# A two-layer transformer kernel on one core: the softmax reciprocals, the LayerNorm, one K stack and the preparing block are moved

## The chip, the cores and the metric

The program runs on one core of a Trainium2 chip. Its time is the device time of one launch in microseconds (us), and smaller is better. Five engines work beside each other, each with its own queue of instructions in program order: TensorE (PE), VectorE (DVE), ScalarE (ACT), GpSimd (POOL) and SyncE (SP). They order each other by semaphores. SyncE and ScalarE issue the DMA transfers.

## The reference

There are 16 sequences of 512 tokens with 128 features. Two layers are computed on each.

```python
# layer 1
xn = layernorm(x)
qk = silu(xn @ wqk + bqk); q = qk*gamma0 + beta0; k = qk*gamma1 + beta1
v  = silu(xn @ wv + bv)
attn = causal( (1 + erf((q k^T / S + rel_pos_bias(table) - mu) / (std*sqrt2))) / 2 )
x1 = x + attn @ v + routed(xn) + relu2(xn @ up.T) @ down.T
# routed: 8 experts, the 2 best of the better group of 4, latent of 64:
#   (relu2((xn @ fc1.T) @ w1[e].T) @ w2[e].T) * score, summed, @ fc2.T
# layer 2
xn = layernorm(x1)
q, k = rope(xn @ Wq.T), rope(xn @ Wk.T); v = xn @ Wv.T      # 16 heads of 8
a = softmax(causal(q k^T / sqrt(8))) @ v @ Wo.T
f = relu(xn @ wi.T + wi_b + lora(top-1 expert)) @ wo.T + wo_b
out = x1 + a + f
```

## The kernel before, in words

**Layer 1** is the function `layer0`. A preparing block of its own comes first. It loads parameters and constants, folds `fc1` with `w1` and `w2` with `fc2` (L167, L169), makes the rows of the relative position bias with two matmuls against a one-hot table (L174, L175), scales them, writes them to DRAM and reads them back with a skewed pattern (L139, L142), and masks the result (L159). When all engines have left that block, the main block begins: it is a software pipeline of turns. In turn s the sequence s is normalised (L599 to L667), s-1 is projected and scored, and s-2 is finished.

**Layer 2** is the function `layer1`; its tiles have names that begin with l1_, which the profile shows as l_. Again each engine runs through turns, 21 of them, and a turn is divided into 20 slots k. With s the number of the turn:

- sequence s gets its LayerNorm: `bn_stats` in slot 10, `bn_aggr` in slot 11 (VectorE), `rstd` in slot 13 (GpSimd, L932 and L933), the normalised values in slots 15, 16 and 19 (L1324);
- sequence s-1 is projected. ScalarE copies q and k in slots 1 and 3, SyncE swaps neighbouring rows by DMA (L840), and GpSimd applies the rotation and splits each result into three bf16 parts (`split`, L884 to L896, slots 4 to 11). SyncE stores the parts to DRAM (L844) and reads them back as the Q stack and the K stack, with twelve loads each (L860). All of that stands in SyncE's queue in the order Q store, Q loads, K store, K loads;
- sequence s-2 has the row maxima of its scores computed: TensorE the scores (L1050, masks by L1068), VectorE the maximum (L1234 to L1239), one of 20 units in each slot from slot 2 on, the last two in slots 0 and 1 of the next turn. Slot 2 waits for the stacks of that sequence;
- sequences s-3 and s-4 have their transposed scores (L1093), exponentials (L980) and products with V (L1110: 32 matmuls in slots 2, 7, 12 and 17). The products' rows go to DRAM (L941);
- for sequence s-4, when its last rows are stored, ScalarE loads denominators and heads in slot 15 (L954, L955), VectorE takes the reciprocals in slot 17 (L1317), and ScalarE stores them in slot 18 (L959) and loads them spread over the heads' rows in slot 1 of the next turn (L966). GpSimd multiplies in slot 12 (L924), TensorE applies Wo in slot 16 (L1179), and the sequence is stored.

What sets the order is this hand-written list of slots. Each engine executes it in order, so an instruction that waits for a semaphore holds everything behind it on its engine. Layer 2 begins with constants: on VectorE the casts of identity and masks (L1213 to L1218), on GpSimd the memsets of V and `low` (L868 to L871), before the first LayerNorm.

## Time and profile before

| | |
|---|---|
| median of 3 runs | 1242.28 us (1240.97 to 1244.28) |
| the profiled execution, its own time | 1251.47 us |
| its span | 1249.4 us |
| TensorE busy, share of the span | 1095.5 us, 88% |
| VectorE busy | 768.8 us, 62% |
| ScalarE busy | 592.4 us, 47% |
| GpSimd busy | 501.7 us, 40% |
| granted clock of TensorE, mean | 0.948 |
| DMA, moved and mean rate | 88.49 MB, 71 GB/s |

The span reaches from the first to the last instruction of one execution. Busy time is what an engine spent in instructions, and the waits between them are looked up by what ended them. Shares over the whole span mix stages with different limits: layer 1 reaches to about 399 us, the fill of layer 2's pipeline to about 532 us, its full turns to about 1132 us, and then it drains.

### The profile page before, as it was taken

Reading aid. Unit: us, or ns where it says so; the run is one execution under the profiler, and the core shown is the slowest. Engines: PE = TensorE matmul, PEld = TensorE weight load, DVE = VectorE, ACT = ScalarE, POOL = GpSimd, SP = SyncE. Lnnn points to the kernel's source line nnn. Section 1 sums busy time; section 2 is a strip of 40 time slices with the busy share of each in tenths; the row PEclk is TensorE's granted clock in tenths of the full one; section 3 lists DMA queues with packets and bytes.
Section 4 is the critical chain, followed back from the end, with each engine's and each line's share of the span. In section 5 each row is a group of like instructions: output and inputs, shape, how many; then the busy total and the mean of one; then the engine's idle time right before and its main releaser. Section 6 shows DMA issues by size and latency. Waiting matters only on the chain.

```text
span 1249.4 us, 25227 instructions
## 1 busy us (share of the span) xinstructions
PE 1095.5 (88%) x10142; PEld 662.9 (53%) x10158; DVE 768.8 (62%) x1605; ACT 592.4 (47%) x818; POOL 501.7 (40%) x476
## 2 busy tenths in 40 slices
PE   2999999999996557999998999999989989987774
PEld 1576766767765324545555555554545555544332
DVE  2767778678674146766766667676666666655400
ACT  0534344344440111665665566666555656554461
POOL 0435344353343645264364265346336236230000
PEclk9999999999999767999999999999999999998876
DMA  5000000000000233333542543453353453351111
GB/s 191 18 9 18 9 18 9 10 18 10 1 1 6 58 75 86 79 100 89 126 109 84 122 110 96 119 129 105 89 113 91 110 123 96 96 114 36 45 63 53
DMA packets 83179, 88.49 MB, mean 71 GB/s; under 512 B 11495, under 2 KB 65784, under 8 KB 82936
## 3 DMA queue, kind: packets, MB, share of 16 engines
q1 hardware_dynamic: 63912, 56.86, 20.2%
q10 hardware_dynamic: 19152, 30.04, 7.5%
q8 instruction: 80, 1.31, 0.5%
q14 instruction: 35, 0.29, 0.1%
HBM read 43.28 MB, written 34.41 MB: 62 GB/s over the span
## 4 chain that ended last, share of the span: by engine, by line
PE 43%; DMA 8%; DVE 7%; issue 3%; ACT 3%; POOL 3%; SPq 0%; ACTq 0%; POOLq 0%
PE l_AVB L1110 11%; PE l_MB L1050 8%; DMA l_heads<-head_rows 6%; PE l_G L1165 5%; PE l_TB L1093 4%; PE l_X L1188 3%; PE l_MB L1068 3%; DVE l_negmax L1234 3%; PE l_TB L1068 2%; DVE l_negmax L1236 2%; ACT l_E L980 2%; PE l_G L1136 1%; PE l_G L1138 1%; PE l_X L1156 1%; PE l_X L1145 1%
## 5 line engine op out<-in xcount | busy, mean ns | idle before, releaser
L980 ACT ACTIVATE l_E<-l_TB 128x1024 f32<-128x1024 f32 x310 | 317.6, 1024 | 290.7 <-PE l_TB L1068 290.7
L1234 DVE TENSOR_REDUCE l_negmax<-l_MB 128x2 f32<-128x1024 f32 x124 | 151.1, 1218 | 115.1 <-PE l_MB L1068 115.1
L1050 PE MATMUL l_MB<-l_K,l_Q 48*128 48x512 bf16 x992 | 124.3, 309 | 69.0 <-DVE l_negmax L1234 36.0
L1236 DVE TENSOR_REDUCE l_negmax<-l_MB 128x2 f32<-128x768 f32 x124 | 118.7, 958 | 91.1 <-PE l_MB L1068 91.1
L1110 PE MATMUL l_AVB<-l_E,l_V 128*16 128x512 f32 (+3 forms) x2048 | 162.7, 462 | 2.9 <-ACT l_E L980 2.9
L908 POOL TENSOR_SCALAR l_mparts<-l_negmax 128x64 bf16<-128x64 f32 x16 | 6.2, 388 | 349.0 <-DVE l_negmax L1239 349.0
L1050 PEld LDWEIGHTS l_MB<-l_K,l_Q 48*128 48x128 bf16 x992 | 33.9, 94 | 199.0 <-DVE l_negmax L1234 66.0
L1093 PE MATMUL l_TB<-l_Q,l_K 51*128 51x512 bf16 x992 | 122.1, 304 | 8.1 <-ACT l_E L980 8.1
L1110 PEld LDWEIGHTS l_AVB<-l_E,l_V 128*16 128x16 f32 x2048 | 55.4, 100 | 97.1 <-issue 77.0
L884 POOL TENSOR_TENSOR l_rope<-l_rope,consts_sb 128x1024 f32<-128x1024 f32 x32 | 75.3, 2352 | 64.9 <-DMA l_rope<-l_rope 64.9
L1068 PE MATMUL l_MB<-l_mask_qk,l_identb 64*128 64x128 bf16 x620 | 95.1, 231 | 0.0
L1068 PE MATMUL l_TB<-l_mask_kq,l_identb 64*128 64x64 bf16 x620 | 94.8, 231 | 0.0
L268 POOL TENSOR_TENSOR l_rh<-l_rw,l_rr 128x512 f32<-128x512 f32 x64 | 80.9, 1277 | 32.5 <-DVE l_rw L566 32.5
L1068 PE MATMUL l_MB<-l_mask_qk_swap,l_ident_swap 64*128 64x128 bf16 x620 | 92.5, 231 | 0.0
L1068 PE MATMUL l_TB<-l_mask_kq_swap,l_ident_swap 64*128 64x64 bf16 x620 | 92.2, 231 | 0.0
L1239 DVE TENSOR_REDUCE l_negmax<-l_MB 128x4 f32<-128x1024 f32 x62 | 75.8, 1223 | 9.9 <-PE l_MB L1068 9.4
L1188 PE MATMUL l_X<-params_sb,l_hid 128*128 128x128 f32 x512 | 81.1, 300 | 0.3
L1165 PE MATMUL l_G<-l_xnT,params_sb 128*128 128x512 f32 x128 | 73.3, 657 | 0.0
L1188 PEld LDWEIGHTS l_X<-params_sb,l_hid 128*128 128x128 f32 x512 | 68.3, 204 | 8.9 <-issue 6.8
L423 PE MATMUL Y<-l_w2f,l_rh 128*128 128x128 f32 x512 | 69.1, 278 | 4.3 <-POOL l_rh L268 3.3
L275 POOL TENSOR_SCALAR l_rstd<-l_mv 128x4 f32<-128x4 f32 x16 | 3.7, 229 | 160.0 <-DVE l_mv L605 160.0
L419 PE MATMUL Y<-l_params,l_hs 128*128 128x128 f32 x512 | 67.6, 274 | 0.0
(180 smaller groups left out, 2272.3 us busy)
## 6 DMA issues: line engine op xcount, KB each, us to landing
head_rows<-l_avs ACTq DMA_DIRECT2D x64, 256.0 KB, 2.1
qk_parts<-l_parts SPq DMA_DIRECT2D x32, 384.0 KB, 4.4
l_Q<-qk_parts SPq DMA_DIRECT2D x192, 64.0 KB
l_K<-qk_parts SPq DMA_DIRECT2D x192, 64.0 KB
l_rope<-l_rope SPq DMA_DIRECT2D x64, 128.0 KB, 2.0
resid<-x SPq DMA_DIRECT2D x16, 256.0 KB, 2.8
l_heads<-head_rows ACTq DMA_DIRECT2D x16, 256.0 KB, 6.4
l_normed<-recip_rows ACTq DMA_DIRECT2D x16, 256.0 KB, 3.3
```

The source lines that it names most:

```text
L268: nc.gpsimd.tensor_tensor(rh[:, c, :], rw[:, c % 2, :], rr[:, b.par, c, :], ALU.mult).then_inc(rh_ok, 1)
L884: tt(x, x, cst1.tile[:, 0:2 * S], ALU.mult).then_inc(rope_ok, 1)
L980: nc.scalar.activation(E[:, buf, 1024 * n:1024 * n + 1024], banks[:, :, :].rearrange("p b c -> p (b c)"), ACT.Exp, scale=SCALE).then_inc(e ...
L1050: pe.matmul(banks[:, h % 2, lo:lo + w], Q[rows, m.par, g, qt * P:w], K[rows, m.par, g, 0:w], start=i < 2, stop=False, skip_group_check=True)
L1068: mm = pe.matmul(out, ident[lanes, :], rhs, start=False, stop=half == 1, skip_group_check=True)
L1093: pe.matmul(banks[:, h % 2, lo:lo + w], K[rows, t.par, g, kb * P:(kb + 1) * P], Q[rows, t.par, g, kb * P:S], start=i < 2, stop=False, skip ...
L1110: mm = pe.matmul(AVB[32 * h:32 * h + VW, kb * P:S], V[:, t.par, kb, 4 * q + h, :], E[:, buf, c:c + w], start=(kb == 0), stop=(kb == NT - 1))
L1165: pe.matmul(G[c % 2][:, :], prm("wi")[:, c * P:(c + 1) * P], xnT[:, :], start=True, stop=False)
L1188: mm = pe.matmul(X[:, i * P:(i + 1) * P], hid[:, c, i * P:(i + 1) * P], prm("wof")[:, c * D:(c + 1) * D], start=(c == 0), stop=(c == NC - 1))
L1234: last = red(negmax[:, m.par, 3, h:h + 2], banks[:, :, :], AX.X, ALU.max, negate=True)
L1236: red(negmax[:, m.par, 2, h:h + 2], banks[:, :, 0:384], AX.X, ALU.max, negate=True)
L1239: last = red(negmax[:, m.par, 1, 4 * j:4 * j + 4].rearrange("p (h b) -> p b h", b=2), banks[:, :, :].rearrange("p b (h n) -> p b h n", n=2 ...
```

## The change

Four things are moved.

- The preparing block of layer 1 is gone. Its steps stand in the first turns of the main block: x of sequence 0 is the first transfer of SyncE, the constants follow it in two pieces, and ScalarE's parameter load is cut in three with the projection's weights first. The table matmuls stand before the first transposes, the folds behind the first projection, and VectorE's casts and copies of the folded weights in front of the first gating. GpSimd masks the bias behind its first `kT`.
- In layer 2 the reciprocals of a sequence are taken in slot 2 of the next turn. The heads are loaded in slot 14, the reciprocals stored in slot 4 of the next turn and loaded spread in its slot 6.
- The LayerNorm of sequence s moves to slots 2 and 3 of VectorE and to slot 3 of GpSimd, ahead of the splits. The constants of layer 2 are made at the head of turn 1 and no longer ahead of turn 0.
- The K stack of sequence 0 is stored and loaded by ScalarE's queue, in turn 2 behind its copy of the next k; in that turn TensorE projects that k ahead of the first maxima. ScalarE's copies of q and k wait for their own side's split alone.

```diff
             def turn(sp, s, on):
+                if s.i == 1:
+                    lo = atc["sel"][0]
+                    sp.dma_start(cst_t[0:BUCKETS, 0:lo], cst0_d[0:BUCKETS, 0:lo]).then_inc(hot_in, 16)
+                    sp.dma_start(cst_t[:, lo:wc], cst0_d[:, lo:wc]).then_inc(cst0_in, 16)
+                if s.i == 2:
+                    skewed_bias(sp)
...
+            fold, rest = at0["fc1"][0], at0["down"][0]
+            act.dma_start(cst.tile[:, :], cst.dram).then_inc(first_in, 16)
+            act.dma_start(prm_t[:, 0:fold], prm0_d[:, 0:fold]).then_inc(first_in, 16)
+            act.dma_start(prm_t[0:LAT, fold:rest], prm0_d[0:LAT, fold:rest]).then_inc(fold_in, 16)
+            act.dma_start(prm_t[:, rest:w0], prm0_d[:, rest:w0]).then_inc(rest_in, 16)
...
+                    if a.i == 0:
+                        folded(pe)
                     hidden(a, 1)
...
+                if s.i == 1:
+                    constants_made(pool)
                 if on[3]:
                     split_max(t)
                 for k in range(4 * UN):
+                    if k == 3 and on[0]:
+                        pool.wait_ge(set_ok, 1)
+                        pool.wait_ge(ln_chain.sem, 2 * (s.i + 1))
...
                     if k in SPLIT_AT and on[1]:
                         split(a, *SPLIT_AT[k])
...
-                    if k == 15 and on[4]:
+                    if k == 14 and on[4]:
                         load_heads(u)
-                    if k == 18 and on[4]:
-                        store_recip(u)
-                    if k == 1 and on[5]:
+                    if k == 4 and on[5]:
+                        store_recip(v)
+                    if k == 6 and on[5]:
                         load_recip(v)
...
-                        if past(part_chain.steps * a.i):
-                            act.wait_ge(part_chain.sem, part_chain.steps * a.i)
+                        if past(a.i):
+                            act.wait_ge(part_chain.sem, part_chain.steps * (a.i - 1) + 3 * (side + 1))
                         nc.scalar.activation(rope[:, side, 0, :], G[side][:, :], ACT.Copy).then_inc(raw_ok, 1)
+                        if a.i == side == 1:
+
+                            store_parts(act, s.back(2), 1)
+                            load_stack(act, s.back(2), 1)
...
+                    if s.i == 2 and k == SHIFT:
+                        general(3, a, m, t, v, on)
...
-            NORMALISED_AT = {15: (0, 1), 16: (2,), 19: (3,)}
+            NORMALISED_AT = {15: (0, 1), 16: (2,), 18: (3,)}
...
-                    if k == 10 and on[0]:
+                    if k == 2 and on[0]:
...
-                    if k == 11 and on[0]:
+                    if k == 3 and on[0]:
...
-                    if k == 17 and on[4]:
-                        dve.wait_ge(o_in, 32 * (u.i + 1))
+                    if k == 2 and on[5]:
+                        dve.wait_ge(o_in, 32 * (v.i + 1))
```

The first place is VectorE in slots 16 to 18 of a full turn before, where `l_negmax` is a row maximum, `l_xn` the normalised sequence and `l_recip` the reciprocals.

```order
L1239 TENSOR_REDUCE l_negmax<-l_MB 128x2x2
L1324 TENSOR_SCALAR l_xn<-resid,l_mv,l_rstd 128x128
L1234 TENSOR_REDUCE l_negmax<-l_MB 128x2
L1317 RECIPROCAL l_recip<-l_denom 128x64
L1332 TENSOR_TENSOR resid<-resid,l_G 128x512
L1234 TENSOR_REDUCE l_negmax<-l_MB 128x2
```

The reciprocal stood between the maxima of slots 17 and 18. The second fence is VectorE in slots 1 to 4 of the same turn of the changed program, where `l_st` and `l_mv` are the LayerNorm's statistics.

```order
L1280 TENSOR_REDUCE l_negmax<-l_MB 128x2x2
L1275 TENSOR_REDUCE l_negmax<-l_MB 128x2
L1346 BN_STATS l_st<-resid 128x6 x4
L1360 RECIPROCAL l_recip<-l_denom 128x64
L1275 TENSOR_REDUCE l_negmax<-l_MB 128x2
L1352 BN_AGGR l_mv<-l_st 128x2 x4
L1277 TENSOR_REDUCE l_negmax<-l_MB 128x2
```

Statistics and reciprocal now stand behind the maximum of slot 2, and the aggregation behind that of slot 3. The next fence is GpSimd at the start of layer 2 before, where `l_V` and `l_low` are constants, `l_rstd` belongs to the LayerNorm and `l_rope` to the split.

```order
L867 MEMSET l_halfneg 128x4
L868 MEMSET l_V 128x3072
L870 MEMSET l_V 128x192
L871 MEMSET l_low 128x512
L932 TENSOR_SCALAR l_rstd<-l_mv 128x4
L933 TENSOR_TENSOR l_rstd<-l_rstd,l_halfneg 128x4
L884 TENSOR_TENSOR l_rope<-l_rope,consts_sb 128x1024
```

This is the same place in the changed program.

```order
L894 MEMSET l_halfneg 128x4
L953 TENSOR_SCALAR l_rstd<-l_mv 128x4
L954 TENSOR_TENSOR l_rstd<-l_rstd,l_halfneg 128x4
L896 MEMSET l_V 128x3072
L898 MEMSET l_V 128x192
L899 MEMSET l_low 128x512
L953 TENSOR_SCALAR l_rstd<-l_mv 128x4
L954 TENSOR_TENSOR l_rstd<-l_rstd,l_halfneg 128x4
L912 TENSOR_TENSOR l_rope<-l_rope,consts_sb 128x1024
```

The memsets moved behind the first `rstd`, and the `rstd` of sequence 1 moved ahead of the split of sequence 0. From here on each turn's `rstd` stands ahead of its splits.

## Rows read from the trace of the kernel before

**Rows 1.** Chain of waits: start us, us, engine or DMA, tile, line.

```profile
532.50 2.28 PE l_AVB L1110 x32
...
577.21 2.28 PE l_AVB L1110 x32
...
620.76 2.28 PE l_AVB L1110 x32
...
669.06 2.28 PE l_AVB L1110 x32
...
1132.27 2.28 PE l_AVB L1110 x32
...
1237.67 1.45 DMA recip_rows<-l_recip
```

**Rows 2.** Waits, 500 to 1120 us: us in total, times, longest us.

```profile
DVE l_recip L1317 <- DMA l_heads<-head_rows: 28.5, 10, 5.0
```

**Rows 3.** Timeline of a disturbed turn: start, us, engine, line, operation [idle before].

```profile
658.27 0.55 DVE L1317 RECIPROCAL l_recip<-l_denom 128x64 f32<-128x64 f32 x1 [3.97 <-DMA l_heads<-head_rows]
...
660.55 0.39 PE L1050 MATMUL l_MB<-l_K,l_Q 48*128 48x384 bf16 x4 [3.14 <-DVE l_negmax L1234]
```

**Rows 4.** Busy time by stretch: us, five engines, PEclk, DMA share, GB/s.

```profile
619.00:620.00 1.00, 0.93 (x4) 0.13 (x5) 0.83 (x1) 0.92 (x1) 0.08 (x1) 1.00 0.54 172
```

**Rows 5.** Timeline of the start of layer 1.

```profile
8.32 2.07 PE L167 MATMUL fold_ps<-l_params 64*128 64x512 f32 x2 [8.32 <-DMA consts_sb<-consts]
...
10.19 1.91 PE L169 MATMUL fold_ps<-l_params 64*128 64x128 f32 x8
...
15.97 0.68 DVE L193 COPY l_w2f<-fold_ps 128x512 f32<-128x512 f32 x1
...
21.61 26.74 SPq L253 DMA_DIRECT2D resid<-x  x5
...
24.66 0.87 DVE L599 BATCH_NORM_STATS2 l_st<-resid 128x6 f32<-128x128 f32 x4 [8.01 <-DMA resid<-x]
...
28.70 1.11 PE L493 MATMUL X<-consts_sb,l_xn 128*128 128x128 f32 x4 [14.17 <-DVE l_xn L587]
...
30.59 2.08 PE L443 MATMUL G<-l_xnT,l_params 128*128 128x512 f32 x2 [0.78 <-DVE l_xnT L667]
```

**Rows 6.** Timeline of the start of layer 2 and of its fill.

```profile
399.70 2.66 POOL L868 MEMSET l_V<- 128x3072 f32 x1
...
400.24 2.20 DVE L1213 CAST l_identb<-consts_sb 128x128 bf16<-128x128 f32 x1
...
404.95 0.87 DVE L1303 BATCH_NORM_STATS2 l_st<-resid 128x6 f32<-128x128 f32 x4
...
440.99 4.10 SPq L860 DMA_DIRECT2D l_K<-qk_parts  x12
...
452.94 0.61 PE L1050 MATMUL l_MB<-l_K,l_Q 48*128 48x512 bf16 x2 [11.88 <-DMA l_K<-qk_parts]
...
453.36 2.34 POOL L884 TENSOR_TENSOR l_rope<-l_rope,consts_sb 128x1024 f32<-128x1024 f32 x1 [17.61 <-DMA l_rope<-l_rope]
...
486.88 0.39 PE L1050 MATMUL l_MB<-l_K,l_Q 48*128 48x512 bf16 x2 [3.51 <-DMA l_K<-qk_parts]
```

**Rows 7.** Timelines of VectorE, GpSimd and SyncE in a quiet turn.

```profile
579.94 1.23 DVE L1234 TENSOR_REDUCE l_negmax<-l_MB 128x2 f32<-128x1024 f32 x1 [1.77 <-PE l_MB L1068]
582.13 0.96 DVE L1236 TENSOR_REDUCE l_negmax<-l_MB 128x2 f32<-128x768 f32 x1 [0.96 <-PE l_MB L1068]
...
598.56 0.37 DVE L1309 BATCH_NORM_AGGREGATE l_mv<-l_st 128x2 f32<-128x6 f32 x4
...
581.64 2.35 POOL L884 TENSOR_TENSOR l_rope<-l_rope,consts_sb 128x1024 f32<-128x1024 f32 x1 [3.84 <-DMA l_rope<-l_rope]
...
601.48 1.04 POOL L933 TENSOR_TENSOR l_rstd<-l_rstd,l_halfneg 128x4 f32<-128x4 f32 x1
...
607.64 4.16 SPq L860 DMA_DIRECT2D l_K<-qk_parts  x12
```

More of the change, by code:

```diff
@@ L799, in value_quad_of, with store_parts, load_stack @@
             return [(u, 2, on[4]), (u, 3, on[4]), (t, 0, on[3]), (t, 1, on[3])][j]
+        def store_parts(eng, a, side):
+            eng.wait_ge(part_chain.sem, part_chain.steps * a.i + 3 * (side + 1))
+            eng.dma_start(qk_d[a.par, side].rearrange("m p n -> p m n"), parts[:, side, :, :]
+                         ).then_inc(parts_out[side], 16)
+        def load_stack(eng, a, side):
+            stack, order = ((Q, QPART), (K, KPART))[side]
+            eng.wait_ge(parts_out[side], 16 * (a.i + 1))
+            if past(UN * 4 * (a.i - 2)):
+                eng.wait_ge(t_ps, UN * 4 * (a.i - 2))
+            if past(16 * 12 * a.i):
+                eng.wait_ge(stack_in[side], 16 * 12 * a.i)
+            for slot, part in enumerate(order):
+                for half in range(2):
+                    lo = 64 * half + slot * DH
+                    rows = qk_d[a.par, side, part].rearrange("(g f d) n -> f d g n", f=2, d=DH)[half]
+                    eng.dma_start(stack[lo:lo + DH, a.par, :, :], rows).then_inc(stack_in[side], 16)
         block = ctx.enter_context(nc.Block())
@@ L918, in turn @@
                 for k in range(4 * UN):
+                    if k == 3 and on[0]:
+                        pool.wait_ge(set_ok, 1)
+                        pool.wait_ge(ln_chain.sem, 2 * (s.i + 1))
+                        pool_chain.begin(pool, s)
+                        pool_chain.step(nc.gpsimd.tensor_scalar(rstd[:, :], mv[:, :, 1], EPS, None, ALU.add))
+                        nc.gpsimd.tensor_tensor(rstd[:, :], rstd[:, :], halfneg[:, :], ALU.pow).then_inc(rstd_ok, 1)
+                        pool_chain.end()
                     if k in SPLIT_AT and on[1]:
```

222 lines of the change are left out of this document (110 added, 112 removed).

## The prediction

> **What bounds the kernel now.** I read the chain of waits first, then the waits grouped by instruction, then the timelines of one quiet and one disturbed turn, and last the start of each layer.
>
> The chain shows layer 2 (the l1_ tiles) as turns of TensorE work. Each turn has one group of value matmuls (L1110) in slot 2. These start at 532.50, 577.21, 620.76 and 669.06, and the thirteenth turn later at 1132.27 [rows 1]. The reader is to see unequal turns. From 577.21 to 620.76 is 43.55 us with hardly an idle gap on TensorE. From 620.76 to 669.06 is 48.30. If all thirteen turns took 43.55, they would need 566.2 us; they take 1132.27 - 532.50 = 599.8. So 33.6 us of this stretch are lost to something that happens in most turns and not in all.
>
> The grouped waits name it: VectorE waits 28.5 us, ten times, in front of the reciprocal L1317 for the DMA of the heads [rows 2]. The disturbed turn shows why that costs TensorE time. The reciprocal starts at 658.27 after 3.97 us of waiting, the row maximum behind it comes only then, and TensorE has been idle 3.14 us at 660.55 [rows 3]. That turn lost 4.75 (48.30 - 43.55), more than the gap; the other 1.6 I count as its after-effect. So in this stage the wait that ends last is VectorE's queue, blocked by a DMA whose result nobody needs until the next turn.
>
> The next limit lies close. At the end of the quiet turn, 619 to 620, the DMA engines are still 54% busy and TensorE is idle 0.07 (0.93 of 1.00 busy) [rows 4]. The last thing in flight is the K stack that the next maxima read. As I read it, it lands just as it is needed.
>
> **Part 1: the preparing block merged into layer 1.** Before, the first LayerNorm starts at 24.66, the first projection (L443) at 30.59 [rows 5]. Afterwards x is the first transfer of SyncE's queue. The same kind of load took 3.05 us from issue to use (21.61 to 24.66), so LayerNorm runs at about 5 to 9 us, under the parameter loads. The first parameters landed at 8.32 before [rows 5]; the first two of ScalarE's are somewhat smaller now, I take 7.5. Then come the two table matmuls (2.5 us at the same slow start, of the kind of L167 and L169), transposes and copy (30.59 - 28.70 = 1.9) [rows 5]: the projection starts near 12.1, which is 18.5 earlier. Against that stands what now lies inside the first turn: the fold matmuls, 2.07 + 1.91 us [rows 5], straight in TensorE's order behind the projection, and five casts and copies on VectorE in front of the gating, the longest of 0.68 [rows 5], some 2.4 in all. TensorE would be at full clock some 2 us earlier than before, since it starts at 7.5 and goes on. 18.5 - 4.0 - 2.4 + 1.4 (most of the warmer clock) = 13.5. The bias's round trip through DRAM starts near 11.5 and its result is needed behind all that, near 24; it is hidden. Bounds: 10 (transfers slowed by sharing, nothing hidden) and 18.5 (all the added work hidden). I take 13.5.
>
> **Part 2: the fill of layer 2.** Constants move from in front of the first LayerNorm to turn 1. LayerNorm began at 404.95, the block at 399.7 [rows 6]: 4.7 us could go. One row speaks against the whole of it. The small cast L1213 (128 columns) took 2.20 from 400.24, to 402.44, while GpSimd's memset of V ran from 399.70 for 2.66, to 402.36 [rows 6]: VectorE was held until the memset ended. In the new order GpSimd issues that memset right behind the first rstd, in the very moment VectorE starts the four normalisations. I take them to be held for 2.7 us, so 2.0 remain; bounds 4.7 and 1.1 (all three memsets in the way).
>
> The Trainium skill (SBUF — State Buffer, section on the two separate sides) says that VectorE and GpSimd share one port pair as an exclusive lock, and that a VectorE operation in a two-port mode waits for the whole GpSimd instruction. The row of L1213 agrees. By that rule the hold is the full 2.66; without it the fill gains those 2.7 us back.
>
> K stack of sequence 0: before, its issue starts at 440.99 and TensorE has it at 452.94 [rows 6], having queued on SyncE behind the Q stack. On ScalarE's queue the store can go out at once (its wait is over when K's split ends) and the twelve loads some 2.4 us sooner than 440.99 less the shift. Bounds: 0 and 4 us. The Trainium skill (DMA: Bandwidth & Descriptors, section on issuing engines) says that DMAs of all issuing engines interleave on the same 16 engines, so that a second issuer saves only the issuing time. By it this gain would be near 0, and the sum 2.4 smaller.
>
> What undoes most of it is the order on GpSimd. The rstd of the next sequence (slot 3) now stands in front of the splits (slot 4), and its input comes from VectorE, where the LayerNorm stands behind the row maximum of slot 2, and that waits for this same K stack. So in turn 2 the split of sequence 1 starts at K's landing + 0.5 + two maxima of 1.22 + LayerNorm 0.87 and 0.37 + rstd 1.3 [rows 6, 7], 5.5, with the gaps between them 5.8, where before it started at 453.36, 0.4 after it [rows 6], because its swaps lay behind K in the queue. Turn 3's maxima need the K stack of sequence 1, 33.5 us after that split (453.36 to 486.88) [rows 6]. Gain at turn 3: 2.0 + 2.4 - 5.3 = -0.9. Without the hold it is +1.8. Sequences 2 and 3 have 4 us or more to spare. TensorE then waits some 10 us instead of 3.5 before turn 3, and whether its slow stretch afterwards gets shorter or longer I leave at 0, bounds -3 and +5.
>
> **Part 3: the steady turns.** The reciprocal goes to the next turn's slot 2, about 12 us after the heads have landed; its 0.55 [rows 3], and LayerNorm's 0.87 [rows 6], must fit there. In the quiet turn VectorE waits 1.77 in front of slot 3's maximum and 0.96 in front of slot 4's [rows 7]: 0.55 + 0.87 = 1.42 fit in the first, 0.37 in the second. So the whole wait of VectorE goes and nothing is paid for it: 33.6 us. ScalarE stores the reciprocals in slot 4 and waits for the store in slot 6, some 4 us later; in the drain such a store took 1.45 [rows 1]. If it took 6, TensorE would wait 1 to 2 us.
>
> What is late next is the K stack. The split L884 starts at 581.64, 4.4 after the turn's mark 577.21, when its swap has landed [rows 7]. Now it waits for slot 3's maximum (579.94 + 1.23), 0.37 and rstd, 1.3 with its addition of EPS (1.04 for the power alone) [rows 7]: near 582.9, that is 1.3 later. From split to K landed is 38.2 in this turn (581.64 to about 619.9; K's issue starts at 607.64) [rows 4, 7], and 33.5 in the fill. The stack must land some 0.75 before the next mark, since slot 2's maxima stand ahead of its values. 5.7 + 38.2 + 0.75 = 44.7 against 43.55: 1.15 lost; with 33.5 nothing. VectorE's removed wait also means less time for DMA in every turn. Between the ends I take 0.45 a turn, 13 x 0.45 = 6. Bounds 0 and 15. Part 3: 33.6 - 6 = 27.6.
>
> The drain: the last heads, reciprocal, load, product, output projection form the same chain, 0.
>
> **Sum.** 13.5 - 0.9 + 27.6 = 40.2 off the profiled execution, whose time is 1251.47 (span 1249.4): 1211.3. That execution stands 9.2 above the median 1242.28. I take the saving as the same there: 1202.
>
> **Rivals.** First, the K stack becomes the bound in every turn: each turn takes 44.7, 15 are lost instead of 6, and a fast turn packs DMA more densely, up to another 5. Time 1211 to 1216. For it: the landing at 620 with nothing to spare. Against: the chain of 33.5.
>
> Second, more is gained: no late K stack (6), no hold by the memset (2.7), a shorter slow stretch (up to 5): 1188 to 1194. For it: only one turn shows the tight landing exactly.
>
> Third, slower than before: the loop GpSimd rstd, split, parts, K stack, maxima, VectorE, rstd closes on itself and sets the turn. To cost more than all gains it must make a turn (33.6 + 12.6) / 13 = 3.55 longer than 43.55, so the way from split to K landed must be over 47.1 - 6.5 = 40.6 in every turn. From that point it decides; at 41.5 the time is 1254. The longest I can show is 38.2.
>
> Fourth, the change doesn't do what it says at the start: x and the first parameters, now in one crowd of transfers, come no sooner than 12, and part 1 gives 6: 1210.
>
> **How the numbers follow.** Forecast 0.62 with its own range 1195 to 1209; K stack bound 0.16; more gained 0.10; weak start 0.08; slower 0.03; 0.01 for gains cancelled to within 0.3% (3.7 us, about what a measurement of this kernel can tell from no change). Range 1190 to 1216, which leaves out the slower case and the tails. Faster 0.96, same 0.01, slower 0.03.
>
> **What would show it.** The wait of the reciprocal for the heads gone from the grouped waits. Marks of slot 2 at 43.6 to 44.5, the granted clock 1.00 in those turns. The split L912 of the new kernel starting 5.7 after each mark, right behind rstd. In the fill, GpSimd's first split of sequence 1 some 6 after the first maxima, and a TensorE wait near 10 us for K before turn 3. The normalisations of sequence 0 stretched beside the memset. The first projection near 12. Wrong it would be if TensorE waits for K in most turns by over 1 us, if ScalarE is blocked in slot 6, or if the projection starts after 17.

## The result, and the profile after

The changed kernel takes 1222.80 us (median of 4 runs, 1217.64 to 1224.36) against 1241.62 of the kernel before on the same chip (median of 4, 1240.40 to 1244.28): ratio 0.9838, 95% interval 0.9804 to 0.9872. Some executions of one kernel run slower than the others; the ratios here and below compare fast executions alone and the medians are over all, so a ratio is not the quotient of two medians. The prediction was 1202 with a range of 1190 to 1216. The direction was right; about half of the gain did not come. A second set of runs on another chip gave 1223.50 (median of 6) and the ratio 0.9788, interval 0.9736 to 0.9840.

The profiled execution after has a span of 1221.9 (before 1249.4) and took 1223.7 (before 1251.47). Its value groups in slot 2 (now L1145), from the chain of waits (start us, us, engine, tile, line), answer to [rows 1]:

```profile
520.92 2.28 PE l_AVB L1145 x32
...
564.74 2.28 PE l_AVB L1145 x32
...
609.42 2.28 PE l_AVB L1145 x32
...
1100.22 2.28 PE l_AVB L1145 x32
```

Thirteen turns take 1100.22 - 520.92 = 579.3, 44.56 each; before 599.8. The gain there is 20.5. The first mark is 11.6 earlier than before, and from the last mark to the end it is 121.7 where before it was 117.1. 11.6 + 20.5 - 4.6 = 27.5, the difference of the spans.

The waits of the steady stretch, 520 to 1100, answer to [rows 2] (engine, tile, line, what it waited for: us in total, times, longest):

```profile
PEld l_X L1223 <- ACT l_hid L1054: 10.1, 26, 1.7
ACT l_hid L1054 <- DMA head_rows<-l_avs: 9.5, 7, 2.3
...
ACT l_hid L1054 <- issue: 4.7, 6, 0.8
...
PE l_X L1223 <- ACT l_hid L1054: 3.9, 6, 1.5
```

The reciprocal (now L1360) has no row left here: 28.5 us of waiting are gone. In their place stands a wait that was not there before. The relus of the FFN's hidden layer (tile `l_hid`, ScalarE, L1054; "hid relus" below) come late, and TensorE's FFN matmuls (L1223) wait for them. The timeline of ScalarE in one slot 14 shows what stands ahead of the relus (start, us, engine or its DMA queue, line, operation; the last row is TensorE's):

```profile
591.32 1.02 ACT L1011 ACTIVATE l_E<-l_TB 128x1024 f32<-128x1024 f32 x1 [0.45 <-PE l_TB L1103]
591.33 0.33 ACTq L972 DMA_DIRECT2D head_rows<-l_avs  x1
591.83 1.05 ACTq L985 DMA_DIRECT2D l_denom<-head_rows  x1
592.91 0.62 ACTq L986 DMA_DIRECT2D l_heads<-head_rows  x1
593.63 1.27 ACT L1054 ACTIVATE l_hid<-l_G,params_sb 128x512 f32<-128x512 f32 x2 [1.29 <-DMA head_rows<-l_avs]
...
594.37 1.07 PE L1223 MATMUL l_X<-params_sb,l_hid 128*128 128x128 f32 x4 [0.50 <-ACT l_hid L1054]
```

The exponential ends at 592.34. The relus start at 593.63, because load_heads, moved from slot 15 to slot 14, is written ahead of them: its wait for the head rows stored in slot 11 and its two DMA issues (L985, L986) stand in ScalarE's queue. In this turn the wait was over at 591.83, while the exponential still ran, and the issues alone made the delay. (The L972 shown is slot 14's own store, for which the load does not wait.) From slot 12's value group to slot 17's it now takes 11.3 to 12.3 us in twelve turns and 14.7 in one; before it was 10.6 in the first turns and 10.9 in the others wherever the reciprocal did not wait.

The starts of the two layers answer to [rows 5, 6]:

```profile
4.49 0.87 DVE L619 BATCH_NORM_STATS2 l_st<-resid 128x6 f32<-128x128 f32 x4 [4.49 <-DMA resid<-x]
...
10.99 2.08 PE L430 MATMUL G<-l_xnT,l_params 128*128 128x512 f32 x2 [0.78 <-DVE l_xnT L693]
...
12.99 2.07 PE L354 MATMUL Y<-l_params 64*128 64x512 f32 x2
...
14.86 1.91 PE L356 MATMUL BC<-l_params 64*128 64x128 f32 x8
...
24.84 1.98 PE L374 MATMUL G<-l_xnT,l_w1f 128*128 128x512 f32 x4
...
31.75 1.13 PE L430 MATMUL G<-l_xnT,l_params 128*128 128x512 f32 x2 [0.20 <-DVE l_xnT L693]
...
389.57 2.66 POOL L896 MEMSET l_V<- 128x3072 f32 x1
389.65 3.65 DVE L1367 TENSOR_SCALAR l_xn<-resid,l_mv,l_rstd 128x128 f32<-128x128 f32 x4 [1.55 <-POOL l_rstd L954]
...
436.60 0.61 PE L1085 MATMUL l_MB<-l_K,l_Q 48*128 48x512 bf16 x2 [21.23 <-DMA l_K<-qk_parts]
...
442.44 2.34 POOL L912 TENSOR_TENSOR l_rope<-l_rope,consts_sb 128x1024 f32<-128x1024 f32 x1
```

The first projection is at 10.99 (before 30.59), with the two folds behind it as foreseen. The rows at 24.84 (the routed part's first matmuls with the folded weights) and 31.75 (the projection of sequence 1) stood before at these times:

```profile
40.61 1.98 PE L389 MATMUL G<-l_xnT,l_w1f 128*128 128x512 f32 x4
...
46.82 1.13 PE L443 MATMUL G<-l_xnT,l_params 128*128 128x512 f32 x2 [0.20 <-DVE l_xnT L667]
```

So the gain is 19.6 at the first projection, 15.8 at the routed matmuls and 15.1 at the second projection. The four normalisations of sequence 0 take 3.65 with the memset beside them. The split of sequence 1 comes 5.84 after the first maxima.

### The profile page after: what moved, and what is told of

Same layout as the page of the kernel before. It is cut to its first block, busy times and chain, and to the rows that moved or that the text cites. A ratio compares the mean times of both kernels' runs of the same rounds, so it can differ in the third digit from the quotient of the medians.

```text
span 1221.9 us, 25243 instructions
## 1 busy us (share of the span) xinstructions
PE 1099.6 (90%) x10158; PEld 661.0 (54%) x10158; DVE 777.7 (64%) x1605; ACT 593.5 (49%) x818; POOL 502.2 (41%) x476
## 4 chain that ended last, share of the span: by engine, by line
PE 47%; DVE 6%; DMA 6%; POOL 3%; ACT 3%; issue 2%; ACTq 1%; SPq 0%; POOLq 0%; DVEq 0%
PE l_AVB L1145 13%; PE l_MB L1085 8%; PE l_TB L1128 5%; PE l_G L1200 4%; PE l_X L1223 4%; PE l_MB L1103 3%; DMA head_rows<-l_avs 3%; PE l_TB L1103 3%; DVE l_negmax L1275 2%; DVE l_negmax L1277 2%; ACT l_E L1011 1%; PE l_G L1214 1%; PE l_G L1171 1%; PE l_G L1173 1%; PE l_X L1191 1%
## 5 line engine op out<-in xcount | busy, mean ns | idle before, releaser
L1145 PE MATMUL l_AVB<-l_E,l_V 128*16 128x512 f32 (+3 forms) x2048 | 163.9, 464 | 3.0 <-ACT l_E L1011 2.9
L1145 PEld LDWEIGHTS l_AVB<-l_E,l_V 128*16 128x16 f32 x2048 | 55.5, 101 | 98.2 <-issue 78.1
L1223 PE MATMUL l_X<-params_sb,l_hid 128*128 128x128 f32 x512 | 82.7, 291 | 5.6 <-ACT l_hid L1054 3.9
L1223 PEld LDWEIGHTS l_X<-params_sb,l_hid 128*128 128x128 f32 x512 | 65.4, 191 | 18.3 <-ACT l_hid L1054 11.0
```

Of the source, the lines that this page charges most:

```text
L1145: mm = pe.matmul(AVB[32 * h:32 * h + VW, kb * P:S], V[:, t.par, kb, 4 * q + h, :], E[:, buf, c:c + w], start=(kb == 0), stop=(kb == NT - 1))
L1223: mm = pe.matmul(X[:, i * P:(i + 1) * P], hid[:, c, i * P:(i + 1) * P], prm("wof")[:, c * D:(c + 1) * D], start=(c == 0), stop=(c == NC - 1))
```

## The experiments

"Thirteen turns" is always the time between the same two marks, "first values" the start of the first value group, "drain" the time from the last of the marks to the end, each in the run's one profiled execution. The kernel before was run beside each set, each on another chip: its median was 1245.20 beside part1_alone, recip_alone, load15 and load14b, 1251.92 beside before_again and the three runs whose names begin with l15_, 1254.34 beside after_again, wait14_issue15, rstd_turn2 and combined, and 1249.12 beside recip_load14 and rstd2_memset.

| kernel | median us | ratio, 95% interval | first values | thirteen turns | drain |
|---|---|---|---|---|---|
| before | 1241.62 | 1 | 510.86 | 599.8 | 117.1 |
| before_again | 1254.21 | 1.0007 (0.9956-1.0059) | 513.76 | 598.5 | 119.3 |
| after | 1222.80 | 0.9838 (0.9804-0.9872) | 499.28 | 579.3 | 121.7 |
| after_again | 1223.50 | 0.9788 (0.9736-0.9840) | 501.84 | 578.3 | 114.6 |
| part1_alone | 1227.60 | 0.9859 (0.9752-0.9967) | 498.98 | 591.4 | 115.4 |
| recip_alone | 1215.45 | 0.9780 (0.9713-0.9847) | 511.71 | 565.6 | 118.3 |
| recip_load14 | 1237.87 | 0.9876 (0.9837-0.9915) | 512.38 | 590.9 | 115.2 |
| load15 | 1205.94 | 0.9702 (0.9637-0.9767) | 500.57 | 564.3 | 116.3 |
| load14b | 1209.47 | 0.9738 (0.9659-0.9817) | 502.65 | 566.2 | 115.8 |
| wait14_issue15 | 1209.82 | 0.9680 (0.9635-0.9724) | 501.37 | 566.3 | 116.1 |
| l15_memset_late | 1204.79 | 0.9673 (0.9589-0.9757) | 501.98 | 565.4 | 116.5 |
| l15_kstack_sp | 1205.55 | 0.9658 (0.9580-0.9735) | 496.75 | 564.3 | 112.7 |
| l15_rstd13 | 1199.76 | 0.9620 (0.9552-0.9689) | 496.49 | 567.0 | 114.1 |
| rstd_turn2 | 1197.33 | 0.9572 (0.9531-0.9613) | 486.59 | 566.8 | 115.8 |
| combined | 1201.12 | 0.9585 (0.9543-0.9627) | 494.65 | 565.8 | 117.9 |
| rstd2_memset | 1192.84 | 0.9543 (0.9515-0.9571) | 489.16 | 565.4 | 115.1 |

**load15: the load of the heads back in slot 15.**

```diff
-                    if k == 14 and on[4]:
+                    if k == 15 and on[4]:
                         load_heads(u)
```

> The changed kernel with one number changed: load_heads is called in slot 15 of ScalarE again, not in slot 14. Theory T (ScalarE's queue: in slot 14 the wait for the head_rows store and the DMA issues of the load stand ahead of the two hid relus, and TensorE's FFN matmuls of slot 15 wait for them): the stretch from slot 12's to slot 17's value matmuls falls from 11.6 to 12.3 us (once 14.7) back to about 10.9, a turn from 44.56 to about 43.5, so 9 to 14 us less in thirteen turns; the relus' waits for head_rows (9.5) and for issue (4.7) are gone. Time 1209 to 1214. Rival R (the turns are longer because the DMA engines are more densely used; where the load stands does not matter): the turns stay at 44.3 to 44.8 and the time within 2 us of 1222.8.

Measured: turns of 564.3 / 13 = 43.40, median 1205.94. Theory T held, and the turns are a little shorter than its 43.5, the time lower than its 1209 to 1214. Rival R, density of DMA, fell. The second profiled execution of the changed kernel has 578.3, so the load's place costs 14.0 to 15.0. The same slot of ScalarE:

```profile
591.93 1.02 ACT L1011 ACTIVATE l_E<-l_TB 128x1024 f32<-128x1024 f32 x1 [0.45 <-PE l_TB L1103]
591.94 0.33 ACTq L972 DMA_DIRECT2D head_rows<-l_avs  x1
592.86 1.26 ACT L1054 ACTIVATE l_hid<-l_G,params_sb 128x512 f32<-128x512 f32 x2
594.00 1.03 ACT L1011 ACTIVATE l_E<-l_TB 128x1024 f32<-128x1024 f32 x1
594.02 0.53 ACTq L985 DMA_DIRECT2D l_denom<-head_rows  x1
594.58 0.62 ACTq L986 DMA_DIRECT2D l_heads<-head_rows  x1
```

The relus follow the exponential at once. The two issues, 0.53 and 0.62, now begin while the next exponential runs (594.00 to 595.03), and ScalarE would have been idle behind it anyway.

**load14b: slot 14, but behind the relus.**

```diff
-                    if k == 14 and on[4]:
-                        load_heads(u)
...
                         nc.scalar.activation(hid[:, c, :], G[c % 2][:, :], ACT.Relu, bias=prm("wi_b")[:, c:c + 1]
                                              ).then_inc(hid_ok, 1)
+                    if k == 14 and on[4]:
+                        load_heads(u)
```

> The changed kernel with load_heads kept in slot 14, but written behind the two hid relus of that slot. Theory T (what hurts is that the load's wait and issues stand ahead of the relus): as with slot 15, turns of about 43.5 us, time 1209 to 1214; ScalarE then waits for the store in front of slot 15's exponential instead, at most some 1 us in some turns. Rival T2 (what hurts is that ScalarE waits for the slot 11 store at all so early; whatever stands behind it, relu or exponential, makes TensorE late): gain half of it or less, turns 44.0 to 44.6, time 1216 to 1223. Rival R (density of DMA): nothing changes.

Measured: 566.2 for the thirteen turns, median 1209.47. So it is the order inside the slot, not the slot: most of the 15.0 us (579.3 - 564.3) is back. T2, by which half or less would return, fell. Most turns are 0.07 longer than with slot 15, two of them by 0.4 and 0.6. The kernels of this table with the load in slot 15 and the moved LayerNorm lie between 564.3 and 567.0, so the rest of 1.9 is no difference that these runs can tell.

**wait14_issue15: the wait ahead of the relus, the issues one slot later.**

```diff
                     if k == 14 and on[4]:
+                        for r in range(2):
+                            act.wait_ge(o_out[r], 16 * 2 * (u.i + 1))
+                    if k == 15 and on[4]:
                         load_heads(u)
```

> The changed kernel, with load_heads split in two: in slot 14 ScalarE still waits for both halves of the head_rows stores ahead of the relus, but the two DMA issues of the load stand in slot 15. Theory W (it is the wait for the store of slot 11 that makes the relus late): the turns stay near 44.3 or longer, time 1216 to 1222. Rival I (it is the 1.1 us of issuing two DMAs ahead of the relus): the turns fall to 43.5, time 1204 to 1209. If both have a part, the turns lie between: the grouped waits of the changed kernel have 9.5 us for the store and 4.7 for issue, so I expect a third of the loss to go: turns of 44.2, time 1215.

Measured: 566.3, median 1209.82. The wait alone costs at most 2.0 of the 15.0; I had expected two thirds of the loss to stay. One of its two waits that reach the relus (0.80 of 1.3 us together):

```profile
594.55 0.69 ACT L1057 ACTIVATE l_hid<-l_G,params_sb 128x512 f32<-128x512 f32 x1 [0.80 <-DMA head_rows<-l_avs]
...
594.83 0.53 ACTq L985 DMA_DIRECT2D l_denom<-head_rows  x1
...
595.39 0.71 ACTq L986 DMA_DIRECT2D l_heads<-head_rows  x1
```

In the changed kernel the row "ACT l_hid <- DMA head_rows: 9.5" had made the wait look like the larger part. It puts a whole stretch down to the releaser that came last, and the issues inside the stretch are not counted as busy. The start of L985 tells when the wait for the stored rows was over. In ten of the thirteen turns it comes 0.4 to 0.6 us behind the start of the exponential ahead of it, so no late store held it. In three it comes 1.2, 0.9 and 2.0 behind. The last of them:

```profile
1079.86 1.02 ACT L1011 ACTIVATE l_E<-l_TB 128x1024 f32<-128x1024 f32 x1 [0.45 <-PE l_TB L1103]
...
1081.88 0.53 ACTq L985 DMA_DIRECT2D l_denom<-head_rows  x1
1082.44 0.63 ACTq L986 DMA_DIRECT2D l_heads<-head_rows  x1
1083.18 1.27 ACT L1054 ACTIVATE l_hid<-l_G,params_sb 128x512 f32<-128x512 f32 x2 [2.29 <-DMA head_rows<-l_avs]
```

So the 14.2 us of ScalarE's idle time ahead of the relus (9.5 + 4.7) are, read turn by turn: 0.77 of plain issuing in each turn, 10.0; issues of L985 that took longer than 0.53 (up to 1.21), 1.6; and late stores in three turns, 2.6. Of these 2.6 only 1.2 reach past the end of the exponential, which agrees with the 1.3 that the wait shows when it stands alone. The rest counts only because the two issues behind a late wait no longer begin under the exponential. No kernel ran with the issues and without the wait, so the share of the issues is read off the trace and not shown by a run.

**recip_alone and recip_load14: the same move on the kernel before.** Only the reciprocal's handling is changed; the second kernel also has load_heads in slot 14.

```diff
-                    if k == 18 and on[4]:
-                        store_recip(u)
-                    if k == 1 and on[5]:
-                        load_recip(v)
+                    if k == 4 and on[5]:
+                        store_recip(v)
+                    if k == 6 and on[5]:
+                        load_recip(v)
...
-                    if k == 17 and on[4]:
-                        dve.wait_ge(o_in, 32 * (u.i + 1))
+                    if k == 2 and on[5]:
+                        dve.wait_ge(o_in, 32 * (v.i + 1))
...
                         nc.vector.reciprocal(recip[:, :], denom[:, :]).then_inc(rec_ok, 1)
```

> The kernel before with the reciprocal's move alone: reciprocal in VectorE's slot 2 of the next turn, store_recip in slot 4, load_recip in slot 6, load_heads left in slot 15; preparing block, K stack and LayerNorm as before. Theory T: the wait of the reciprocal for the heads is gone and nothing comes in its place, turns of 43.5 to 43.7 us from the fifth turn's mark on, 33 us less than the profiled execution of before; against the median of before some 9 less than that, if that execution was an unlucky one: time 1214 to 1220. Rival R (denser turns run into the DMA engines): turns of 44.3 or more, time 1225 to 1232. Rival D (the drain grows by the recip's place alone): the drain from the last steady mark to the end is 4 to 5 us longer here too.

> The kernel before with the reciprocal's move and load_heads in slot 14, everything else as before (LayerNorm in slots 10 and 11, preparing block, K stack). Theory (the moved load alone costs the turns; it needs neither the moved LayerNorm nor the merged block): slot 12 to 17 takes 11.6 to 12.4 us instead of 10.9, thirteen turns near 580 us instead of 565.6, time 1228 to 1231 against 1215.45 with slot 15. Rival (the relus are only late because GpSimd's and VectorE's new order shifts something else into that slot): turns of 43.5 to 43.8, time 1215 to 1219.

Measured: 565.6 (43.51 a turn) and 1215.45; with slot 14 590.9 and 1237.87. The reciprocal's move is worth 599.8 - 565.6 = 34.2, and nothing in the other engines takes it back. (The old layer 2 takes 591.4 in part1_alone; against that it is 25.8.) The expected time held, and rival D fell: the drain is 118.3, against 117.1 and 119.3 before. The moved load by itself costs 25.3 there, more than in the full change and more than expected (turns near 580, time 1228 to 1231). In four of its turns the load's first issue starts 1.4 to 2.2 us behind the start of the exponential; the changed kernel has one such turn. ScalarE in one of the worst turns of recip_load14:

```profile
610.32 0.53 ACTq L954 DMA_DIRECT2D l_denom<-head_rows  x1
610.88 1.04 ACTq L955 DMA_DIRECT2D l_heads<-head_rows  x1
612.03 1.27 ACT L1019 ACTIVATE l_hid<-l_G,params_sb 128x512 f32<-128x512 f32 x2 [2.88 <-DMA head_rows<-l_avs]
```

Here the store is the cause, and not a long issue: L954 starts 2.2 behind the start of the exponential (608.12). Why the store lands later with the old order, I did not settle.

**part1_alone: the preparing block merged, layer 2 as before.** (layer1() is that of the kernel before, word for word.)

> The kernel before with the preparing block merged into layer 1 and nothing else; layer 2 is word for word that of before. Theory: layer 2 starts 13.4 us earlier and runs as before, time 1228 to 1230. Rival: the start of layer 1 gains, but the later clock or the loads of layer 2's parameters give part of it back: gain under 11, time above 1231.

Measured: first values 498.98, 11.9 earlier than in the first profiled execution of the kernel before and 14.8 earlier than in the second (513.76); median 1227.60 with a wide interval. The value of the merged block stands at 12 to 15. Its thirteen turns take 591.4, although layer 2 is that of the kernel before with 599.8 and 598.5: the turns of one program vary by 8 us between executions. Its fill gives the reference for part 2. The first maxima and the split of sequence 1:

```profile
440.37 0.61 PE L1076 MATMUL l_MB<-l_K,l_Q 48*128 48x512 bf16 x2 [13.40 <-DMA l_K<-qk_parts]
440.71 2.34 POOL L910 TENSOR_TENSOR l_rope<-l_rope,consts_sb 128x1024 f32<-128x1024 f32 x1 [18.43 <-DMA l_rope<-l_rope]
```

Against 436.60 and 442.44 after: the maxima are 3.8 earlier with the change, the split 1.7 later. From the start of layer 2 to the first split of sequence 0 it is 16.5 here (386.30 to 402.81) and 14.2 after (386.48 to 400.66): the moved constants gain 2.3, where 2.0 was said.

**l15_rstd13: the rstd pair behind the splits.** (On load15; the whole pair with its waits is taken out of slot 3 and stands in slot 13, below the splits, in every turn.)

```diff
-                    if k == 3 and on[0]:
-                        pool.wait_ge(set_ok, 1)
...
+                    if k == 13 and on[0]:
+                        pool.wait_ge(set_ok, 1)
+                        pool.wait_ge(ln_chain.sem, 2 * (s.i + 1))
```

> The changed kernel with load_heads in slot 15, and the rstd pair of GpSimd back in slot 13, behind the splits (LayerNorm's statistics stay in slots 2 and 3). Compared with the same kernel without the second edit. Theory C (the coupling of the prediction: in turn 2 the rstd in front of the splits holds the split of sequence 1 until 5.5 to 5.9 us after the first maxima): the split of sequence 1 starts within 1 us of the first maxima instead of 5.87 after them, the idle gap of TensorE before turn 3 (5.93 there) is gone or under 2, and layer 2's first values come 3 to 5.5 us earlier; time 1200.5 to 1203. Rival C2 (the swaps of sequence 1 on SyncE's queue or TensorE's order in turn 2 bind right behind it): the split starts earlier, the first values under 2 us earlier, time 1204 to 1206.

Measured: the split of sequence 1 at 429.97, well before the first maxima at 442.58, first values at 496.49 (load15: 500.57), median 1199.76. Theory C held at the first values, with 4.1 us; the split came much earlier than its "within 1 us of the first maxima". But the first maxima are 5.0 later than in load15. There the K store of sequence 0 left ScalarE's queue at 417.08, here at 428.31: it stands behind the copy of sequence 1's K side, and that copy now waits for the late rstd of turn 1. So the change's two edits depend on each other.

**l15_kstack_sp: the K stack of sequence 0 back on SyncE.** (On load15; the `if a.i:` on SyncE and the two calls on ScalarE are undone.)

> The changed kernel with load_heads in slot 15, and the K stack of sequence 0 back on SyncE's queue behind the Q stack. Theory K (the second queue saves next to nothing, because the transfers of both queues share the 16 DMA engines; from the split of sequence 0 to the first maxima it is 37.53 us in both the merged block alone and the full change): the way from that split to the first maxima stays at 37.5 within 0.7 us and the time within 1.5 of 1205.9. Rival K2 (the queue was worth the 2.4 us of the prediction, and something else in the new order ate it): first maxima 2 to 3 us later, time 1208.

Measured: from the split of sequence 0 to the first maxima 34.9 us (load15 37.5, part1_alone 37.5, the changed kernel 35.9), median 1205.55 against 1205.94. The 37.5 within 0.7 that I expected was missed, to the side that speaks against a gain by the second queue. ScalarE's queue was worth nothing that these runs can tell. The kernel before shows why:

```profile
427.38 4.11 SPq L860 DMA_DIRECT2D l_Q<-qk_parts  x12
...
432.07 1.15 POOL L896 TENSOR_TENSOR l_parts<-l_rest,l_parts 128x512 bf16<-128x512 f32 x1
...
433.25 0.38 SPq L844 DMA_DIRECT2D qk_parts<-l_parts  x1
```

SyncE has issued the Q loads by 431.49, and the split of K ends at 433.22, so the K store goes out at 433.25 as soon as its data are there. It never queued behind the Q stack, and a second queue had nothing to save. What is left is the transfer, in the changed kernel:

```profile
417.75 8.02 DMA qk_parts<-l_parts
425.79 0.54 ACTq L845
...
429.87 6.60 DMA l_K<-qk_parts
```

From the store's issue to its loads it takes 8.02 us here, 7.74 in the kernel before, 6.85 in part1_alone and 5.40 in this run (417.34 to 422.74). The Trainium skill (DMA: Bandwidth & Descriptors, section on issuing engines that are not separate queues) says that all issuers' DMAs interleave on the same 16 engines, and a second issuer saves only sequencer time. The run agrees with the second half of it: nothing was gained. The interleaving it does not show by itself.

**l15_memset_late: the memsets behind the normalisations.** (On load15.)

```diff
             def constants_made(pool):
+                pool.wait_ge(xn_ok, 1)
                 nc.gpsimd.memset(V[:, :, :, :, :], 0.0).then_inc(set_ok, 1)
```

> The changed kernel with load_heads in slot 15, and GpSimd's memset of V and the two behind it wait until the four normalisations of sequence 0 are done. Theory H (VectorE's four normalisations, 3.65 us with the memset beside them against 1.1 alone, are held by the memset): the four take 1.1 to 1.2 us, the transposes and everything behind come 2.5 us earlier, first maxima 2.5 earlier, time 1203 to 1204. Rival H2 (the memset moved behind them only holds the next VectorE operations, the casts or the copy that TensorE needs): the four take 1.1, but the first split of sequence 0 is under 1 us earlier, time as without the edit, 1205 to 1207.

Measured:

```profile
389.89 1.11 DVE L1368 TENSOR_SCALAR l_xn<-resid,l_mv,l_rstd 128x128 f32<-128x128 f32 x4 [1.55 <-POOL l_rstd L955]
...
391.06 2.71 POOL L897 MEMSET l_V<- 128x3072 f32 x1 [1.21 <-DVE l_xn L1368]
```

The four take 1.11 instead of 3.65, a hold of 2.5, as theory H says, and the first split comes 1.96 sooner after the rstd. The Trainium skill (SBUF — State Buffer, section on the two separate sides) says that VectorE and GpSimd share a port pair as an exclusive lock; the two times agree with it. But the first maxima are not earlier (437.61 against 437.58 in load15), where 2.5 was expected: the way from split to maxima was 38.7 here, and lies between 34.9 and 38.7 in these executions. The time, 1204.79, is within the noise.

**rstd_turn2, combined, rstd2_memset: towards a better version.** rstd_turn2 is load15 with the rstd pair in slot 13 in turn 2 alone. combined adds the edits of l15_kstack_sp and l15_memset_late, rstd2_memset only the latter.

```diff
-                    if k == 3 and on[0]:
+                    if k == 3 and on[0] and s.i != 2:
...
+                    if k == 13 and on[0] and s.i == 2:
+                        pool.wait_ge(set_ok, 1)
+                        pool.wait_ge(ln_chain.sem, 2 * (s.i + 1))
```

> load_heads in slot 15, and GpSimd's rstd pair in slot 13 in turn 2 alone (in slot 3 in all other turns). In the variant with rstd in slot 13 everywhere the K store of sequence 0 on ScalarE went out at 428.3 instead of 417.1, because it stands behind sequence 1's copies, and those come after the late rstd of turn 1. Theory: with only turn 2's rstd moved, the K stack of sequence 0 lands as in the slot 15 variant (first maxima near 437.5), the split of sequence 1 no longer waits for them and starts before 430, and the first values come at 492 to 496 instead of 500.57; time 1196 to 1201. Rival (early swaps, splits and stores of sequence 1 share the DMA engines with sequence 0's stacks): first maxima 2 to 3 us later, first values near 497, time 1200 to 1203.

> The same with two more edits: the K stack of sequence 0 on SyncE's queue, and GpSimd's three memsets behind the four normalisations of sequence 0. Theory: the memset edit gives 1 to 2 us at the first split (2.0 in its own run relative to the rstd), the K stack on SyncE nothing or up to 2 us; time 1194 to 1199. Rival: the swaps of sequence 1 stand behind the K stack in SyncE's queue, so the split of sequence 1 starts only near 430 and the gain of the turn 2 edit shrinks: time 1199 to 1203.

> load_heads in slot 15, rstd of turn 2 in slot 13, and the three memsets behind the normalisations of sequence 0; the K stack of sequence 0 stays on ScalarE's queue. Theory (in the run with the K stack on SyncE as well, the swaps of sequence 1 stood behind that stack, and the split of sequence 1 came at 437 instead of 424; the memset edit itself is worth up to 2 us): split of sequence 1 at 422 to 425, first values at 485 to 488, time 1194 to 1198. Rival (it was the memset edit that spoilt the fill): split near 437, first values near 494, time near 1201.

Measured, rstd_turn2: 1197.33, first values at 486.59, 14.0 earlier than in load15 and below the range I gave.

```profile
423.92 2.34 POOL L912 TENSOR_TENSOR l_rope<-l_rope,consts_sb 128x1024 f32<-128x1024 f32 x1 [4.76 <-DMA l_rope<-l_rope]
...
435.52 0.61 PE L1092 MATMUL l_MB<-l_K,l_Q 48*128 48x512 bf16 x2 [19.99 <-DMA l_K<-qk_parts]
```

The split of sequence 1 starts 11.6 before the first maxima, not 5.8 behind them, and sequence 0's K stack is no later. The medians differ by less, 1205.94 and 1197.33; 2.5 us of the gain are given back in the thirteen turns (566.8 against 564.3), and the two sets ran on different chips. combined, on the chip of rstd_turn2, has the median 1201.12. The executions of the two overlap (1194.34 to 1202.36 against 1192.63 to 1202.38), so the time alone does not part them, but its first values are at 494.65, 8.1 later. Its split of sequence 1:

```profile
437.14 2.34 POOL L912 TENSOR_TENSOR l_rope<-l_rope,consts_sb 128x1024 f32<-128x1024 f32 x1 [20.15 <-DMA l_rope<-l_rope]
```

With the K stack on SyncE the swaps of sequence 1 stand behind it, and the split waits 20.15 for them, 4.76 in rstd_turn2. So the second queue has a use after all: it takes the K stack out of the way of the next swaps. In the changed kernel that could not be seen, since the rstd held the split anyway.

rstd2_memset has the lowest median: 1192.84 (1191.79 to 1197.52), ratio 0.9543, interval 0.9515 to 0.9571. The cause asked for is settled: the split is back at 422.96, so it was the queue that spoilt combined's fill and not the memset. Whether its memset edit gives anything over rstd_turn2 is open; the runs are of different chips and the first values (489.16 against 486.59, and 485 to 488 expected) say no.

**after_again and before_again: how much varies.**

> The changed kernel, unchanged, beside the next three. Theory D (the drain of 121.7 us in its first profiled execution, against 114 to 117 in the variants with load_heads in slot 15, is partly the load in slot 14 and partly the granted clock): drain 117 to 122, turns of 44.3 to 44.8, time 1218 to 1224. Rival (the first profiled execution was an unlucky one): drain 115 to 117 and turns under 44.2, time under 1217.

> The kernel before, unchanged, to see how much of its time varies. Theory S (the wait of the reciprocal for the heads differs from execution to execution): this execution's thirteen turns lose an amount other than the 34 us of the first profiled one, and its total time moves with that amount, at 1234 to 1255, while start, fill and drain stay within 2 us. Rival: the total moves by the granted clock, with the same stalls.

Measured: the changed kernel again has 578.3 for thirteen turns, but a drain of 114.6 instead of 121.7. The whole drain in each execution (us, five engines, PEclk, DMA share, GB/s), first the changed kernel's first execution:

```profile
1100.00:1222.00 122.00, 79.37 (x822) 35.18 (x818) 29.65 (x36) 50.63 (x57) 7.04 (x11) 0.72 0.15 49
```

and its second:

```profile
1102.00:1217.00 115.00, 70.85 (x816) 33.86 (x808) 29.23 (x36) 50.35 (x57) 6.60 (x9) 0.78 0.16 52
```

The same instructions, at a mean granted clock of 0.72 against 0.78 of the full 2.4 GHz, keep TensorE busy for 79.4 or 70.9 us. So theory D's part on the load fell: the load stands in slot 14 in both. Over all sixteen traces the drain was 112.7 to 121.7, and it goes with the mean granted clock in it, whatever the kernel: 112.7 at 0.80, 114.2 to 115.2 in four traces at 0.78, 119.3 at 0.73 (before_again) and 121.7 at 0.72. The 4.6 us that the drain "lost" came with the clock and belong to the execution. What set the clock is not settled.

The kernel before, profiled again, lost as much in its turns (598.5) and took 1255.88. Theory S fell for this pair: the stalls hardly differ (27.9 us in front of the reciprocal, 28.5 in the first), and the span is 3.8 longer by the start and fill (2.9) and the drain (2.2). The 591.4 of part1_alone, with 23.1 us in front of the reciprocal, says that they can differ. 52 later executions of it on four chips lie between 1234.18 and 1268.76, the medians of the four sets between 1245.20 and 1254.34. The first profiled execution, 1251.47, was therefore an ordinary one, and the three runs with the median 1242.28 lay low. Why they did is not settled.

## Why the prediction was wrong

Its sum, off the profiled execution: 13.5 - 0.9 + 27.6 + 0 = 40.2. Measured: 13.4 - 1.8 + 20.5 - 4.6 = 27.5.

- **Part 1, 13.5: the sum right, by errors that cancel.** Layer 2's first VectorE instruction, the memset of l_parts, starts 13.4 earlier (386.48, before 399.83). The projection gained 19.6 where 18.5 was said, and the folds took 2.07 and 1.91 as read from [rows 5]. Of the 1.4 for a warmer clock little is there: from the projection to the routed matmuls 3.8 of the gain go, 0.2 less than the folds take (in part1_alone, with the same layer 1 and its projection at 11.54, it is 3.2, 0.8 less). To the second projection another 0.7 goes, where 2.4 was said for VectorE's casts and copies, and 1.7 later in layer 1, which the prediction did not have; where it goes is open. That the total is met so closely is luck. The rival of a weak start fell.
- **Part 2, -0.9: the mechanisms right, two sizes off.** The hold by the memset was 2.5 (said 2.7). The split of sequence 1 came 5.84 behind the first maxima (said 5.8), and TensorE waited 7.85 for K before turn 3 (said 10). The K stack by ScalarE's queue was sized at +2.4 and gave about 0, because its premise was wrong: the K store had not "queued on SyncE behind the Q stack" but went out 0.03 us after the split of K ended (433.22, 433.25). By the rule that was cited beside it (the Trainium skill, DMA: Bandwidth & Descriptors, section on issuing engines) it would have been near 0, and the runs side with the rule. The fill was -1.8 (11.6 at the first mark, less 13.4), and 0.3 to 3.7 worse at the first values than the merged block alone in the five traces with the change's fill unaltered but for load_heads.
- **Part 3, "so the whole wait of VectorE goes and nothing is paid for it: 33.6": the first half right.** recip_alone gives 34.2, off the same profiled execution.
- **"What is late next is the K stack", 6 lost: wrong.** This step failed. TensorE never waited for K between 520 and 1100, and with load15 thirteen turns take 564.3, less than the 566.2 of undisturbed ones. What was late next was the hid pair, behind the moved load_heads on ScalarE: 15.0 lost, no term of the sum. The load's wait and its two issues were part of the change, and the step never asked what stands behind them in ScalarE's slot 14; of ScalarE's moved work it looked at the reciprocals' store and load alone (slots 4 and 6). It looked for the next limit where the trace of before seemed tight. The split did start 5.7 behind the mark, right behind rstd (570.46 after 564.74), but the stack did not need the 38.2 from there: in that turn the DMA engines moved nothing from 606 to 609, so it had landed within 35.6, over 3 us before the next mark at 609.42. 6 said against 13.1 measured (33.6 - 20.5): that is the largest error inside the profile, and of the wrong cause.
- **The drain, 0: right on average.** The 4.6 lost in that execution was not lost in the next one.
- **"I take the saving as the same there": wrong.** 9.2 was subtracted because the profiled execution stood above the median of three runs. The changed kernel's profiled execution stands 0.9 above its median. This step makes 8.3 of the 20.8 us between 1202 and 1222.8.

The rivals fell with it: the K stack as the bound of every turn, which gave 1211 to 1216, had the wrong cause and still too small a price; "more is gained" and "slower than before" did not come. Of what would show it wrong, only "ScalarE is blocked" came near, and it named slot 6, not slot 14.

## What to carry to other kernels

When a DMA issue moves, list what stands behind it on its issuing engine in the new slot, and who waits for that. Here 1.15 us of issuing ahead of two activations cost 0.71 us in a turn without any delay, and with late stores and longer issues it took back 15 of the 34 us that the reciprocal's move had brought; one slot later, or two lines lower, it is nearly free. When a wait is put down to a DMA, look whether the engine's own issues lie in the same stretch, and when they started. Before a transfer is given another queue, look whether its issue stood behind anything. And a single profiled execution beside a median of three runs says little on which is the ordinary one: take the saving from the profiled execution as a share, and leave the offset in the range.

## What the runs showed that I had not expected

- Of the 14.2 us that ScalarE stood idle ahead of the relus, late stores made 2.6 and the two issues the rest, though the grouped row put 9.5 down to the stores.
- One and the same DMA issue on ScalarE's queue (L985, the load of l_denom) took 0.53 us in most turns of the changed kernel and up to 1.21 in others; with the load in slot 15 it took 0.53 to 0.59.
- Moving one rstd pair in one turn of the fill brought the first values 14.0 us forward against load15 (12.7 to 16.1 against the five traces with the change's fill), about as much as the merged preparing block.
- The drain of one and the same kernel varied by 7 us with the granted clock (0.72 against 0.78).
- The turns of one and the same layer 2 took 599.8, 598.5 and 591.4 in three profiled executions.
